# Six expert-weight buffers in the first feed-forward, and the second batch's norm between the first batch's attention projections

## What was changed

The ring of the first feed-forward has six buffers in place of five. The first five experts are loaded where they were; the loads of the sixth stand in the plan after the lists and the first three gathers, as its gate and up halves lie in the region of the routing tiles. Later loads of the ring are for experts six ahead. In the attention, `stats` and `rstd` of batch 1 come behind the first projection of batch 0, and `apply` behind the second. Each block's product of a projection waits for that block's transposed copy alone, where all four were waited for ahead of the first.

```diff
--- before.py
+++ after.py
@@ -87,7 +87,7 @@
 LAST_BESIDE = (0, BATCH - 1)
 
 NORMED_EARLY = ("F", 1, 0)
-RING_W, RING_X, RING_Y = (5, 5), (3, 3), (2, 3)
+RING_W, RING_X, RING_Y = (6, 5), (3, 3), (2, 3)
 
 
 class Signal:
@@ -353,7 +353,7 @@
     pending = [i for i in left if i[0] in ("silu", "hid", "so") and (*PRODUCT[i[0]], *i[1:]) in plan]
     products = [i for i in left if i[0] in ("sg", "su", "sd")]
     own = [i for i in left if i[0] == "fetch"]
-    weights = ([("w_up", 0, e), ("w_down", 0, e)] for e in range(RING_W[0]))
+    weights = ([("w_up", 0, e), ("w_down", 0, e)] for e in range(RING_W[0] - 1))
     chain = itertools.chain(front_steps(0, BATCH - 1), route_steps(0, BATCH - 1),
                             [[("merge", 0)], [("lists", 0), ("turnover", 0)] + [("gather", 0, n) for n in range(RING_X[0])]])
     plan += own[:OUT[0]]
@@ -376,7 +376,7 @@
                 plan.append(made)
                 pending.append((TAKER[made[0]], *made[1:]))
     assert not products
-    plan += pending
+    plan += [(name, 0, RING_W[0] - 1) for name in ("w_up", "w_down")] + pending
     done = [i for i in plan if i[0] in ("sg", "silu", "su", "hid", "fetch", "sd", "so")]
     return plan, done
 
@@ -533,15 +533,14 @@
 
 
     plan = [("xa_in", 0), ("attn_w",), ("xa_in", 1), ("xa_in", 2)]
-    for b in range(2):
-        a = ("A", b)
-        plan += [("stats", a), ("rstd", a), ("apply", a)]
-        if b == 0:
-            for c in range(HC):
-                plan += [("turn", a, c), ("turned", a, c)]
-            for r in range(REP + 1):
-                plan += [("proj", 0, r), ("projected", 0, r)]
-            plan += [("values", 0), ("valued", 0)]
+    first, second = ("A", 0), ("A", 1)
+    plan += [("stats", first), ("rstd", first), ("apply", first)]
+    for c in range(HC):
+        plan += [("turn", first, c), ("turned", first, c)]
+    norm = iter(([("stats", second), ("rstd", second)], [("apply", second)]))
+    for r in range(REP + 1):
+        plan += [("proj", 0, r), ("projected", 0, r)] + next(norm, [])
+    plan += [("values", 0), ("valued", 0)]
     plan += [("bias", b, t) for b in range(2) for t in range(QT)]
     nsteps, lag = BATCH * REP * QT, 5
     beside, pending = [], []
@@ -601,17 +600,19 @@
         self.ff_xnT = [{q: turned[q % 2] for q in range(BATCH)}]
         self.feed_forward(sb, 0)
         self.list_memory(sb, 0)
+        routing = sb.at
         self.route_memory(sb, 0)
         after = sb.at
         self.scan_memory(sb)
         behind = sb.at
         self.row_memory(sb)
         sb.at = after
-        self.weight_memory(sb, 0, RING_W[0])
+        self.weight_memory(sb, 0, RING_W[0] - 1)
         self.gather_memory(sb, 0)
         assert sb.at <= behind
         sb.at = behind
         self.expert_memory(sb, 0)
+        self.last_weights(sb, routing, after)
         sb.at = start
         turned = [sb.cut([HC, BANK]) for _ in range(RING_T)]
         self.ff_xnT.append({q: turned[q % RING_T] for q in range(BATCH)})
@@ -673,6 +674,13 @@
         ring = self.ff[m].setdefault("ring", [])
         for _ in range(n):
             ring.append((sb.cut([HC, INTER]), sb.cut([HC, INTER]), sb.cut([IC, H])))
+
+    def last_weights(self, sb, routing, after):
+
+        down = sb.cut([IC, H])
+        sb.at = routing
+        self.ff[0]["ring"].append((sb.cut([HC, INTER]), sb.cut([HC, INTER]), down))
+        assert sb.at <= after
 
     def gather_memory(self, sb, m):
         self.ff[m]["xe"] = [sb.cut([ROW]) for _ in range(RING_X[m])]
@@ -825,9 +833,9 @@
 
         self.xe_in = [sig(f"xe_in{s}", "gather", by=16, where=lambda m, p, s=s: p % RING_X[m] == s) for s in range(3)]
         self.up_in = [sig(f"up_in{r}", "w_up", parts=range(2), by=16,
-                          where=lambda m, e, i, r=r: e % RING_W[m] == r) for r in range(5)]
+                          where=lambda m, e, i, r=r: e % RING_W[m] == r) for r in range(max(RING_W))]
         self.down_in = [sig(f"down_in{r}", "w_down", parts=range(2), by=16,
-                            where=lambda m, e, i, r=r: e % RING_W[m] == r) for r in range(5)]
+                            where=lambda m, e, i, r=r: e % RING_W[m] == r) for r in range(max(RING_W))]
         self.gate_made, self.up_made = sig("gate_made", "up"), sig("up_made", "up")
         self.gated, self.hidden = sig("gated", "up"), sig("hidden", "up")
         self.flipped, self.hid_turned = sig("flipped", "flip"), sig("hid_turned", "flip")
@@ -1132,8 +1140,8 @@
         out = bank[ring.bank("proj", b, r)]
         PE.wait_bank(ring, "proj", b, r)
         PE.wait_ge(p.attn_w, 8)
-        PE.wait_ge(ring.taken_by["act"], "turn", ("A", b), HC - 1)
         for c in range(HC):
+            PE.wait_ge(ring.taken_by["act"], "turn", ("A", b), c)
             w = p.wq[:, c, r * P:(r + 1) * P] if r < REP else p.wk[:, c, :]
             i = nc.tensor.matmul(out[:, :], w, p.a_xnT[:, c, :], start=c == 0, stop=c == HC - 1)
         i.then_inc(*ring.made.up("proj", b, r))
```

## What the kernel has to compute

```python
x = L0_attn_a_x                                    # [8, 512, 512]
x = x + state_space_scan(layernorm(x))             # sequential in the 512 positions, 16 states
x = x + ffn(layernorm(x))
x = x + attention(layernorm(x))                    # 16 query heads, 4 key/value heads, causal
x = x + ffn(layernorm(x))

def ffn(h):                                        # h: [4096 tokens, 512]
    scores = softmax(h @ gate_w.T)                 # 64 experts
    topk_w, topk_i = top_k(scores, 6)
    # each expert takes its first 64 tokens: rows are gathered, then
    y = (silu(buf @ w_gate[e]) * (buf @ w_up[e])) @ w_down[e]      # 512 -> 352 -> 512
    # weighted by topk_w and added back to the tokens' rows
    return y + (silu(h @ sw_gate) * (h @ sw_up)) @ sw_down         # shared expert, 512 -> 704 -> 512

def attention(h):
    q, k, v = h @ Wq.T + bq, h @ Wk.T + bk, h @ Wv.T + bv
    # rotary factor on q and k, causal softmax per head, then @ Wo.T + bo
```

## Where the time went without the edit

| what | before |
|---|---|
| time, median of 3 (lowest, highest) | 3121.56 us (3118.14, 3124.62) |
| the profiled execution: its time, its span | 3126.43 us, 3124.6 us |
| PE busy | 2789.8 us (89%) |
| DVE busy | 1774.1 us (57%) |
| ACT busy | 1293.8 us (41%) |
| POOL busy | 1528.7 us (49%) |
| DMA moved | 557.80 MB, mean 179 GB/s |
| one expert's weights, by DMA issue | gate 704 KB, up 704 KB, down 512 KB + 192 KB |
| mean granted TensorE clock | 0.948 |

### Profiler output for the unedited kernel

The page is one execution under the profiler, slowest core; times in us unless marked ns, Lnnn a source line. Parts: engine busy times, 40 slices in busy tenths (PEclk is TensorE's granted clock), DMA queues, the critical chain, the costliest instruction groups (busy, mean ns, idle before and its releaser), DMA issues.

```text
span 3124.6 us, 38071 instructions
## 1 busy us (share of the span) xinstructions
PE 2789.8 (89%) x13772; PEld 1501.1 (48%) x13772; DVE 1774.1 (57%) x3723; ACT 1293.8 (41%) x2681; POOL 1528.7 (49%) x943
## 2 busy tenths in 40 slices
PE   4668988989998889988858999999899999999998
PEld 2454654545555534433335555555545454444443
DVE  5899999999999732221236666665534344222222
ACT  4557576675765301110116666666612210111111
POOL 5999999999999412111125555554400000111212
PEclk7669999999998999999979999999999999999999
DMA  5454544545545569999930000001034323999997
GB/s 185 143 171 156 191 164 158 195 164 175 181 153 180 208 237 356 340 346 335 311 105 1 28 28 28 28 28 69 33 103 172 105 85 86 304 357 331 340 352 206
DMA packets 198957, 557.80 MB, mean 179 GB/s; under 512 B 24880, under 2 KB 26800, under 8 KB 198256
## 3 DMA queue, kind: packets, MB, share of 16 engines
q1 hardware_dynamic: 180624, 513.27, 47.7%
q0 software_dynamic: 17088, 40.90, 5.8%
q10 hardware_dynamic: 1056, 1.18, 0.1%
HBM read 479.50 MB, written 75.79 MB: 178 GB/s over the span
## 4 chain that ended last, share of the span: by engine, by line
PE 47%; DMA 5%; DVE 4%; ACT 3%; POOL 2%; issue 2%; SPq 1%; POOLq 0%; DVEq 0%; ACTq 0%
PE bank L1091 9%; PE bank L990 5%; PE bank L1011 5%; PE bank L1025 5%; PE bank L1117 4%; PE bank L1138 4%; DMA arena<-in_w_up 3%; PE bank L1195 3%; PE bank L1172 3%; ACT arena L1709 2%; PE bank L1160 2%; POOL arena L1884 2%; PE bank L1184 1%; DVE arena L1505 1%; PE bank L1085 1%
## 5 line engine op out<-in xcount | busy, mean ns | idle before, releaser
L1788 POOL TENSOR_TENSOR arena<-arena 128x1024 f32<-128x1024 f32 x256 | 607.7, 2374 | 5.8 <-DMA arena<-scratch_bc 2.8
L1646 ACT ACTIVATE bank<-arena 128x512 f32<-128x512 f32 x512 | 346.5, 689 | 322.9 <-DVE arena L1284 203.0
L1884 POOL TENSOR_TENSOR arena<-arena 128x2048 f32<-128x2048 f32 (+3 forms) x128 | 296.7, 2320 | 278.9 <-DVE arena L1514 278.9
L962 PE MATMUL bank<-arena 128*128 128x128 f32 x2048 | 304.5, 302 | 141.8 <-POOL arena L1794 141.6
L1709 ACT ACTIVATE arena<-arena 128x256 f32<-128x256 f32 (+3 forms) x512 | 286.1, 562 | 199.1 <-DVE arena L1505 168.9
L962 PEld LDWEIGHTS bank<-arena 128*128 128x128 f32 x2048 | 259.7, 156 | 225.8 <-POOL arena L1794 177.2
L1794 POOL TENSOR_TENSOR arena<-arena 128x512 f32<-128x512 f32 x256 | 333.7, 1304 | 19.8 <-DVE arena L1284 19.7
L1091 PE MATMUL bank<-arena 128*64 128x352 f32 x2048 | 331.6, 478 | 0.0
L1284 DVE TENSOR_TENSOR_SCAN arena<-bank,arena 128x512 f32<-128x512 f32 x256 | 310.9, 1214 | 26.7 <-POOL arena L1788 18.6
L1284 DVE TENSOR_TENSOR_SCAN bank<-bank,arena 128x512 f32<-128x512 f32 x256 | 308.5, 1205 | 0.0
L990 PE MATMUL bank<-arena 128*128 128x512 f32 x640 | 290.1, 596 | 5.7 <-ACT arena L1618 3.1
(11 more groups left out here) (139 smaller groups left out, 4074.1 us busy)
## 6 DMA issues: line engine op xcount, KB each, us to landing
arena<-scratch_bc SPq DMA_DIRECT2D x128, 1024.0 KB, 5.4
arena<-in_w_gate SPq DMA_DIRECT2D x128, 704.0 KB, 12.3
arena<-in_w_up SPq DMA_DIRECT2D x128, 704.0 KB, 14.4
arena<-in_w_down SPq DMA_DIRECT2D x128, 512.0 KB, 15.5
arena<-in_w_down SPq DMA_DIRECT2D x128, 192.0 KB, 17.6
scratch_x<-arena SPq DMA_DIRECT2D x16, 1024.0 KB, 4.6
scratch_xn<-arena SPq DMA_DIRECT2D x15, 1024.0 KB, 4.1
arena<-scratch_x SPq DMA_DIRECT2D x44, 256.0 KB, 6.1
```

The lines of the kernel that those rows point to most:

```text
L962: i = nc.tensor.matmul(y[:, t * P:(t + 1) * P], w[:, n, t * P:(t + 1) * P], p.ident, is_transpose=True, start=False, stop=g == GROUPS - 1 ...
L1646: nc.scalar.activation(bank[p.da_bank(k, n)][:, :], block_of(p.dt, b, c), ACT.Exp, scale=p.alog[:, c, state:state + 1]).then_inc(*p.decaye ...
L1788: nc.gpsimd.tensor_tensor(out=p.hb[k % HB], in0=over(block_of(p.dtx, b, c), 1, NG), in1=p.bc[k // 2 % NBC][:, 0], op=ALU.mult).then_inc(*p ...
L1884: nc.gpsimd.tensor_tensor(out=own, in0=own, in1=over(p.rden[:, k % 2, :], 2, width), op=ALU.mult).then_inc(*p.divided.up(k))
```

## A guess before measuring

Weight transfers, with full DMA engines at 336 GB/s, were taken to pace the expert stage, and batch 1's norm to delay the first mask. 3121.6 - 3.4 - 9 = 3109 us, between 3102 and 3116.

## Measured

The kernel needs nearly the same time, 0.4% less.

The changed kernel takes 3106.05 us (median of 6 runs, 3102.51 to 3111.64) where the kernel before takes 3118.36 us in the same comparison (3113.49 to 3124.62). The ratio is 0.996, 95% interval 0.9945 to 0.9975: 12.5 us less, between 7.8 and 17.2. Timed again beside the last experiment, it came out at 0.9948 (0.993 to 0.9965), 16.2 us less.

A forecast was written before the change was run, and what follows sets the result against it.

The forecast's parts named there:

- the ring: First feed-forward's expert stage: a sixth buffer takes 6.4 us off its end, less 2 to 4 us at the start; net 3.4.
- the norm's new place: Start of the attention: batch 1's norm falls into DVE's 2.68 us gaps, the first mask starts about 1619, 9 us go.
- Nothing is given back: Attention, behind the first mask: POOL's biases start earlier too, so nothing there gives the 9 us back.
- The wait for single blocks: Attention projections: brings nothing, as the last attention weights release the first projection, not the copies.
- the price at the start: Barrier behind the first three gathers: 2 to 4 us longer beside the sixth load's 2.16 MB, delaying every later request.
- The way to a slower kernel: Gathers queue behind the sixth expert's bytes, experts start 8 us later, statistics hold up projection copies; about 3124 us.

The follow-up runs named there:

- the last experiment: Six buffers with the norm in its old place, the sixth expert's loads moved behind the barrier, against the kernel before: 3109.16 us, ratio 0.9971 (0.9958 to 0.9983).

## Looking back

### Why the prediction was right, and which of its terms was off

The forecast was 3109 us from 3121.6, some 12.4 us less: 3.4 for the ring and 9 for the norm's new place. Measured were 12.5 us less (7.8 to 17.2), and 16.2 on a second timing, so that the first came out within 0.2 us of the forecast is luck. The main cause of the gain is the norm of batch 1 leaving the path at the start of the attention: alone, with five buffers, it took 8.1 us off (ratio 0.9974, 0.9963 to 0.9985). The sixth buffer gives the rest.

**The norm's new place: forecast 9 us; right, and a little less was measured.** The forecast said that batch 1's statistics and scaling, 2.46 and 5.68 us of DVE in front of the first mask, would fit into DVE's gaps between the projection copies. They did: the copies fell behind for one scaling and had caught up by the last, and the mask came 22.9 to 24.6 us after the first projection in place of 31.6 us. The forecast's own estimate of that distance was 22.6 us. The lower value came where the first projections took 17.4 us, the 24.5 to 24.6 where they took 19.0 to 19.1 us; in the changed kernel's first profile the granted clock was 0.65 in the 5 us in which they began. The old order, with the norm behind the values, shows the same two cases: 31.6 us with projections of 17.4 us, and 33.3 us where they took 19.1 us, in the kernel with five buffers and the last expert's weights left out. Compared at like length of the projections, the new order brings the mask 8.7 us forward in both cases.

**Nothing is given back: right, and there is a little more.** From the first mask to the experts of the second feed-forward, the new order took about 3 us less again (1022.2 us against 1025.5 in the means of four profiles each). One thing that the traces show there is TensorE's clock. In the old order PE has nearly nothing to do while DVE scales. With six buffers and the old order the stretches around the first mask read (columns: PE, PEld, DVE, ACT, POOL, clock, DMA share, GB/s):

```profile
1600.00:1611.00 11.00, 1.47 (x11) 0.45 (x10) 9.11 (x14) 0.00 (x0) 6.71 (x6) 0.74 0.00 0
1611.00:1625.00 14.00, 12.37 (x49) 6.65 (x49) 6.53 (x28) 9.40 (x28) 11.27 (x6) 0.59 0.00 1
```

PE is busy for 1.47 of 11 us, and in the 14 us behind them the mean granted clock is 0.59; the next eight projection products take 5.15 us there. In the changed kernel they take 3.63 us, and the clock is 1.00 from 1600 to 1630. Over all eight profiles the mean clock in the 14 us behind the first mask was 0.58, 0.59, 0.59 and 0.73 in the old order and 1.00 in each of the new. The 0.73 is the kernel before: its clock had risen when those eight products began, they took 3.67 us, and its way from the mask to the experts of the second feed-forward was 1023.0 us, where the other three needed 1026.2 to 1026.4 and the new order 1021.2 to 1022.6. So most of the 3 us goes with the clock, and against the kernel before itself only 0.5 to 1.8 us of it is seen. The Trainium skill's page "TensorE: Matmul & The Clock Gate", section "What's actually happening", has only two levels, 1.2 and 2.4 GHz; the traces agree as far as they go, with 0.50 where PE was idle from 1570 to 1580 and 1.00 in the stretches just named, and means like 0.59 hold some of each.

**The wait for single blocks brings nothing: right.** The new order with the old wait has the mask 24.6 us after the first projection, the changed kernel 24.5. The first projection is released by the rotary factors, the last of the attention's inputs to be loaded, before and after:

```profile
1589.30 7.02 DMA arena<-in_rope
...
1596.41 17.41 PE bank L1138 x40
```

```profile
1578.73 6.37 DMA arena<-in_rope
...
1585.24 19.02 PE bank L1146 x40
```

**The ring: forecast 3.4 us net; this term was too small by the traces.** It was made of one expert's transfer, 6.4 us, less 2 to 4 us for the slower gathers. Its first part held: the DMA engines are as full as before and no faster, and the stage ends earlier by about that one transfer (5.4 us between the closest two profiles with five and six buffers, 8.2 us between the means). One row was misread on the way, without a term that hung on it: the 18.66 us at the stage's end were taken for PE's wait, but they are the last transfer from issue to landing, for which PE waited 3.1 us. The step that failed is that the price at the start "delays every later request". The barrier did get longer, from 7.0 to 9.6 us, within the estimate. But with the sixth load behind the barrier, and the barrier at 6.8 and 6.95 us (with the new order and with the old), the way from the first gather to the first projection took 475.4 and 474.1 us, against 474.7, 475.5 and 473.7 us with the load beside the gathers. So the 2.6 us did not reach the end of the stage; the sixth load occupies the engines at once in either place. The Trainium skill's page "DMA: Bandwidth & Descriptors", section "Queues, rings and completion order", says that an engine goes round its queues a packet at a time; the trace agrees, as the gathers beside 2.16 MB of weights got 2.6 us longer and not by the whole load.

Against five buffers the stretch is 8.2 us shorter. 6.4 us of it is what the expert fetched ahead should give, at the rate of 336 GB/s. The other 1.8 us is less than what lies between the two profiles with five buffers (4.0 us), so a second effect of the deeper ring isn't shown, though the waits changed their shape: PE waited 40.4 and 43.9 us for weights with five, about half of it in front of the down products, and 31.5 to 35.9 us with six, at most 1.2 us of it there.

**What stays open.** By the timings six buffers with the norm in its old place gave 3.4 us (0.9975 to 1.0002, so no gain is not ruled out) with the load beside the gathers and 9.1 us (0.9958 to 0.9983) behind the barrier, and with the norm in its new place 12.5 and 16.2 us against 20.0. Both pairs point to some 4 to 7 us for the place, which the stretches do not show and the overlapping intervals do not prove. The first of these four kernels ran in two groups, six runs at 3110.9 to 3115.6 us and six at 3121.4 to 3130.4, and only one run, of the faster group, has a profile: where the slower ones lose their time no trace here shows. So the medians put the ring's worth between 3 and 9 us, and a better place for the sixth load is likely but not settled. The way to a slower kernel that the forecast named (gathers behind all of the sixth load, projection copies held up by a late input) did not come: the gathers lost 2.6 us, and the statistics began 0.7 us after the first copy.

### What to carry to other kernels

An engine's queue is in program order, so a norm for the next batch that stands ahead of the first mask costs its whole length on the path; the same work put between copies that wait for another engine is nearly free (the first mask came 8.7 us earlier for 10 us of norm), and it spares TensorE an idle stretch behind which its clock was lower here. Where transfers are full for a whole stage, one more buffer can be counted on for the bytes that it lets in before the stage fills; more than that was not shown. A wait lengthened at the stage's head need not reach its end if the engines are busy meanwhile, and a load left out at its tail gained 2.5 us here, with no gain inside the interval, as the last pairs were PE's own work.

### What was not expected of the hardware

The scan stage, which no kernel here changes, ended (by POOL's first gather) between 1103.4 and 1111.6 us after the start in eight profiles. The three kernels with five buffers lie at 1110.6 to 1111.6 and the five with six at 1103.4 to 1110.5. Nothing in the plan differs there, so this may be scatter; but at 8.2 us it is about as large as either part of the change, and with the 4.0 us between two profiles of one expert stage it is why single profiles misled here: 21.9 us between the first two, 12.3 us between the medians.
